# A group's four edge tiles summed at their offsets in one bank, and added to the node table at once

**Profile.** How to read it: one execution, slowest core, us unless ns; L and a number is a source line. 1 busy time by engine, 2 the same in 40 slices (tenths; PEclk the granted TensorE clock), 3 DMA queues, 4 the chain that set the end, 5 groups by cost and what they waited for, 6 DMA issues and landing times.

```text
span 986.3 us, 31634 instructions
## 1 busy us (share of the span) xinstructions
PE 886.5 (90%) x8449; PEld 768.3 (78%) x8449; DVE 831.2 (84%) x2896; ACT 535.2 (54%) x1415; POOL 657.6 (67%) x679
## 2 busy tenths in 40 slices
PE   3569999999999999999979759999999999999888
PEld 2458989888988898998967558888877877877764
DVE  7458999999999999999858779999998989999862
ACT  3335555555555555555523556666666656666551
POOL 8187777777777777777311077777777777777760
PEclk9669999999999999999979869999999999999997
DMA  5544555454545554545100112222222222222211
GB/s 104 156 99 106 118 117 120 114 116 115 117 116 116 116 114 112 114 113 115 34 1 1 34 33 49 47 46 43 46 43 45 44 45 44 44 46 44 42 25 33
DMA packets 149282, 73.66 MB, mean 75 GB/s; under 512 B 109441, under 2 KB 137553, under 8 KB 149241
## 3 DMA queue, kind: packets, MB, share of 16 engines
q1 hardware_dynamic: 127961, 40.37, 18.5%
q0 software_dynamic: 21280, 32.80, 15.0%
HBM read 68.91 MB, written 4.14 MB: 74 GB/s over the span
## 4 chain that ended last, share of the span: by engine, by line
DVE 35%; issue 21%; POOL 21%; PE 14%; DVEq 5%; ACT 2%; DMA 1%; SPq 1%; POOLq 1%; ACTq 0%
POOL kv L527 21%; DVE acc L1294 6%; DVE ff_space L1269 5%; DVE columns L1269 5%; DVE alpha L1328 4%; DVE prod L1320 3%; DVE acc L1491 2%; PE ps_spare L670 2%; DVE ff_space L1436 2%; DVEq L1286 2%; DVE vals L1337 1%; PE ps_edge L821 1%; DVE columns L1436 1%; PE ps_edge L642 1%; DVE collect L1279 1%
## 5 line engine op out<-in xcount | busy, mean ns | idle before, releaser
L527 POOL DMA_INDIRECT kv<-kv_table,idx x338 | 329.8, 976 | 122.9 <-issue 97.6
L527 POOL DMA_INDIRECT kv<-h_table,idx x312 | 298.6, 957 | 125.5 <-issue 93.6
L1294 DVE TENSOR_TENSOR acc<-acc,ps_sum 68x128 f32 x416 | 118.2, 284 | 30.4 <-issue 15.0
L821 PE MATMUL ps_edge<-kv_sb,ff_space 125*128 125x192 bf16 x1300 | 118.3, 249 | 17.5 <-ACT kv_sb L1082 10.8
L821 PEld LDWEIGHTS ps_edge<-kv_sb,ff_space 125*128 125x128 bf16 x1300 | 109.9, 99 | 28.9 <-issue 11.7
L1101 ACT ACTIVATE apart<-iota_w,minus_rel 128x128 bf16<-128x128 f32 x416 | 131.3, 386 | 0.0
L1491 DVE TENSOR_TENSOR acc<-acc,ps_sum 64x128 f32 x416 | 118.6, 285 | 14.8 <-PE ps_sum L845 1.3
L734 PE MATMUL ps_sum<-collect,vals 128*68 128x128 f32 x832 | 113.3, 279 | 16.3 <-DVE vals L1337 16.3
L821 PE MATMUL ps_edge<-kv_sb,columns 125*128 125x192 bf16 x1300 | 115.9, 246 | 7.0 <-DVE columns L1436 7.0
L821 PEld LDWEIGHTS ps_edge<-kv_sb,columns 125*128 125x128 bf16 x1300 | 108.0, 98 | 17.3 <-DVE columns L1436 11.3
L642 PE MATMUL ps_edge<-qwin,spread 128*128 128x64 f32 x832 | 106.8, 272 | 13.4 <-DMA qwin<-q_table 13.2
(11 more groups left out here) (236 smaller groups left out, 1428.9 us busy)
## 6 DMA issues: line engine op xcount, KB each, us to landing
drow<-rel_table SPq DMA_DIRECT2D x104, 128.0 KB
qwin<-q_table SPq DMA_DIRECT2D x416, 32.0 KB
ea<-in_eaT SPq DMA_DIRECT2D x416, 16.0 KB
kv<-kv_table,idx POOLq DMA_INDIRECT x338
kv<-h_table,idx POOLq DMA_INDIRECT x312
idx<-in_srcg SPq DMA_DIRECT2D x208, 2.0 KB
out<-h_sb SPq DMA_DIRECT2D x6, 125.0 KB
kv_table<-kv_sb SPq DMA_DIRECT2D x1, 728.0 KB
```

Of the source, the lines that this page charges most:

```text
L527: pool.indirect_dma_start(out=kv[b][:, j, 0:width], out_offset=None, in_=table, in_offset=bass.IndirectOffsetOnAxis(ap=idx[b][:, j:j + 1], ...
L821: last = nc.tensor.matmul(bank[:, 0:PIECES3 * D], hot[b // BATCH][:, t, (b % BATCH) * P:(b % BATCH + 1) * P], h_pieces[:, t, :, :].rearran ...
L1294: nc.vector.tensor_tensor(window, window, ps_sum[b % 2][0:VD, j * P:(j + 1) * P], ALU.add).then_inc(added, 1)
```

**Old kernel.**

| what | value |
|---|---|
| time, median of 3 runs (lowest, highest) | 989.69 us (988.13, 990.13) |
| the profiled execution: time, span | 988.12 us, 986.3 us |
| busy share of the span: PE, PEld, DVE, ACT, POOL | 90%, 78%, 84%, 54%, 67% |
| busy share from 100 to 400 us: PE, DVE, ACT, POOL | 97%, 92%, 55%, 76% |
| granted TensorE clock from 100 to 480 us | 1.00 |
| gathers of the first edge stage, first to last | 44.4 to 478.3 us |
| weighted values of the last group made at | 503.1 us |

**Task.**

```python
xn = layernorm(x)
Q, K, V = xn @ w_q, xn @ w_k, xn @ w_v          # 4 heads of 16
a_exp = exp((Q[row] * K[col]).sum(-1) / sqrt(16))
denom = segment_sum(a_exp, row, N)
a = a_exp / (denom[row] + 1e-16)
out = segment_sum(V[col] * a[:, :, None], row, N)
```

**Change tried.** TensorE first clears the group's whole bank (512 columns) by a bf16 product with zeros, then accumulates the four tiles' products into it, each at the distance of its first node from the first tile's; it loads three such distances per group into registers. VectorE adds 512 columns of the bank to `acc` in one operation, at one address, after two one-hots; before, the one-hots stood between the four adds. The weights of the turn are widened from 64 to 128 columns and the inner dimension of the projection from 64 to 128 rows, with zeros in the rows that count.

```diff
-        wqkv_sb = sb("wqkv_sb", [D, 3 * D])
+        zeros_b = zeros[:, :].bitcast(BF16)
+        wqkv_wide = sb("wqkv_wide", [P, 3 * D])
+        wqkv_sb = wqkv_wide[0:D, :]
...
-        turned_sb = x1_flat[0:D, 0:P]
-        picked_sb = x1_flat[:, P:P + PIECES3 * D // 2].bitcast(BF16)
+        turned_sb = x1_flat[:, 0:P]
+        picked_wide = x1_flat[:, P:2 * P].bitcast(BF16)
+        picked_sb = picked_wide[:, 0:PIECES3 * D]
...
-        acc = sb("acc", [P, ACC_COLS])
+        acc = sb("acc", [P, N + G * P])
+        shift_i = sb("shift_i", [1, GROUPS, G], I32)
...
-        turned_ps = ps_spare[1][0:D, 0:P]
+        turned_ps = ps_spare[1][:, 0:P]
...
+            def load_shifts(group):
+
+                _, shifts = nc.values_load_multi_w_load_instructions(
+                    shift_i[0:1, :, :].rearrange("p g j -> p (g j)")[:, bass.ds(group * G + 1, G - 1)],
+                    engines=[ET.PE], min_val=0, max_val=(G - 1) * P,
+                    skip_runtime_bounds_check_because="each tile holds an edge of every node that it spans, so it "
+                                                      "spans at most 128 nodes and the next begins within 128")
+                return shifts
+
+            def clear_sums(bank):
+
+                nc.tensor.matmul(bank[0:VD, :], zeros_b[:, 0:VD],
+                                 ident_b[:, :].unsqueeze(1).to_broadcast([P, G, P]), start=True, stop=False)
...
-                    ins = nc.tensor.matmul(turned_ps, picked_sb[:, k * D:(k + 1) * D], ident_b[:, :],
+                    ins = nc.tensor.matmul(turned_ps, picked_wide[:, k * D:(k + 2) * D], ident_b[:, :],
...
-                nc.tensor.matmul(projected_ps, turned_sb, wqkv_sb[:, D:3 * D], start=True, stop=True
+                nc.tensor.matmul(projected_ps, turned_sb, wqkv_wide[:, D:3 * D], start=True, stop=True
...
+                    shifts = load_shifts(group)
+                    if not (first and b < 2):
+
+                        pe.wait_ge(added, group - 1)
+                    clear_sums(ps_sum[b % 2])
                     pe.wait_ge(vals_made, group + 1)
                     pe.wait_ge(weights_made, group + 1)
                     pe.wait_ge(collect_made, group + 1)
-                    if not (first and b < 2):
-
-                        pe.wait_ge(added, G * (group - 1))
                     for j in range(G):
-                        last = nc.tensor.matmul(ps_sum[b % 2][0:VD, j * P:(j + 1) * P], vals[b % 2][:, j, :],
-                                                collect[b % 2][:, j, :], start=True, stop=True)
+                        at = bass.ds(shifts[j - 1], P) if j else slice(0, P)
+                        last = nc.tensor.matmul(ps_sum[b % 2][0:VD, at], vals[b % 2][:, j, :],
+                                                collect[b % 2][:, j, :], start=False, stop=j == G - 1)
                     last.then_inc(summed, 1)
...
-                nc.scalar.activation(turned_sb, turned_ps, ACT.Identity, bias=cols_sb[:, 1:2], scale=cols_sb[:, 0:1]
+                nc.scalar.activation(turned_sb[0:D, :], turned_ps[0:D, :], ACT.Identity, bias=cols_sb[:, 1:2], scale=cols_sb[:, 0:1]
...
+            nc.vector.memset(wqkv_wide[D:P, :], 0.0)
+            nc.vector.memset(turned_sb[D:P, :], 0.0)
+            nc.vector.memset(picked_wide[:, PIECES3 * D:], 0.0)
...
+            starts = base_i[0:1, :].rearrange("p (g j) -> p g j", j=G)
+            nc.vector.tensor_tensor(shift_i[:, :, :], starts, starts[:, :, 0:1].to_broadcast([1, GROUPS, G]),
+                                    ALU.subtract).then_inc(windows_made, 1)
...
-            def add_windows0(group, b, none_before, between):
-
-                _, bases = nc.values_load_multi_w_load_instructions(
-                    base_i[0:1, bass.ds(group * G, G)], engines=[ET.DVE], min_val=0, max_val=N - 1,
+            def add_window(group, b, none_before):
+
+                _, (base,) = nc.values_load_multi_w_load_instructions(
+                    base_i[0:1, bass.ds(group * G, 1)], engines=[ET.DVE], min_val=0, max_val=N - 1,
                     skip_runtime_bounds_check_because="dst is a node's number, the first of a tile never padding")
                 dve.wait_ge(summed, group + 1)
-                for j in range(G):
-                    if not (none_before and j == 0):
-                        dve.wait_ge(added, group * G + j)
-                    window = acc[0:VD, bass.ds(bases[j], P)]
-                    nc.vector.tensor_tensor(window, window, ps_sum[b % 2][0:VD, j * P:(j + 1) * P],
-                                            ALU.add).then_inc(added, 1)
-                    between(1)
+                if not none_before:
+                    dve.wait_ge(added, group)
+                window = acc[0:VD, bass.ds(base, G * P)]
+                nc.vector.tensor_tensor(window, window, ps_sum[b % 2][0:VD, :], ALU.add).then_inc(added, 1)
...
                     if not (first and b == 0):
-                        add_windows0(group - 1, (b - 1) % 2, first and b == 1, one_hots)
+                        one_hots(2)
+                        add_window(group - 1, (b - 1) % 2, first and b == 1)
                     one_hots(NT)
```

More of the change, by code:

```diff
@@ L729, in edges0 @@
                     pe.wait_ge(collect_made, group + 1)
-                    if not (first and b < 2):
-                        pe.wait_ge(added, G * (group - 1))
                     for j in range(G):
-                        last = nc.tensor.matmul(ps_sum[b % 2][0:VD, j * P:(j + 1) * P], vals[b % 2][:, j, :],
-                                                collect[b % 2][:, j, :], start=True, stop=True)
+                        at = bass.ds(shifts[j - 1], P) if j else slice(0, P)
+                        last = nc.tensor.matmul(ps_sum[b % 2][0:VD, at], vals[b % 2][:, j, :],
+                                                collect[b % 2][:, j, :], start=False, stop=j == G - 1)
                     last.then_inc(summed, 1)
             emptied(last_of("qkv", 1))
+            pe.wait_ge(windows_made, 3)
             rounds(pe, edges0)
             keep_warm(WARM_UPS["den"])
-            pe.wait_ge(added, G * GROUPS)
+            pe.wait_ge(added, GROUPS)
             for half in range(2):
@@ L1254, in _ @@
             dve.wait_ge(emptied_dve, last_of("qkv", 1)[2])
-            dve.wait_ge(windows_made, 2)
+            starts = base_i[0:1, :].rearrange("p (g j) -> p g j", j=G)
+            nc.vector.tensor_tensor(shift_i[:, :, :], starts, starts[:, :, 0:1].to_broadcast([1, GROUPS, G]),
+                                    ALU.subtract).then_inc(windows_made, 1)
+            dve.wait_ge(windows_made, 3)
             link(nc.vector.tensor_copy(positions, iota_w[:, :]))
@@ L1356, in _ @@
             rounds(dve, edges0)
-            add_windows0(GROUPS - 1, (RING - 1) % 2, False, lambda count: None)
+            add_window(GROUPS - 1, (RING - 1) % 2, False)
             for half in range(2):
@@ L1365, in _ @@
                                          ).then_inc(emptied_dve, 1)
-            dve.wait_ge(added, G * GROUPS)
+            dve.wait_ge(added, GROUPS)
             for half in range(2):
```

**After the run.** Faster: a run takes 2.4% less time than it did.

| | median | lowest, highest |
|---|---|---|
| before | 988.91 us | 987.47, 990.13 (4 runs) |
| after | 965.36 us | 961.48, 966.98 (4 runs) |

The ratio is 0.9762, 95% interval 0.9737 to 0.9786. The change is faster by 23.5 us, more than twice the 11 us forecast, and just outside the range.

A forecast was written before the change was run, and what follows sets the result against it. The prediction took VectorE and TensorE as both nearly full in the first edge stage, with TensorE deciding after the change; clearing and lost stalls cancel, leaving 10 us of waiting plus a little: 989.7 - 11 = 979 us, range 966 to 991.

The forecast's parts named there:

- the 11 us forecast: First edge stage: predicted whole gain, 10 us of waiting for VectorE plus a little for a smaller gap ahead of the turn.
- VectorE's relief hands the pace to TensorE: First edge stage: VectorE should need about 3.8 us per group instead of about 4.2, so TensorE decides.
- The register load on TensorE: Offset load not hidden behind queued products: up to 0.34 us per group, 35 us in all, about 1005 us; slower 0.19.
- a clearing product and stalls of 25 us each that cancel: TensorE, first edge stage: some 25 us of added clearing against 25 us of stalls lost.
- 10 us of waiting for VectorE: First edge stage: of TensorE's wait for VectorE's weighted values, 10 us was expected back.
- the 14.5 us that the waits showed for TensorE's products: TensorE's only regular wait, for VectorE's weighted values, 14.5 us over the whole first edge stage.
- The clearing product was put at 25 us: TensorE's added product of 512 columns: at most 0.26 us per group, some 25 us in all.
- The 99 ns that the forecast scaled by columns: Time at which 192-column TensorE products were said to follow one another; basis for the clearing product's 0.26 us.
- The stalls: TensorE idle ahead of sums and projection, at changes between narrow and full products: 0.24 us per group, 25 us; most should go.
- the 13.1 us of "issue" idle time ahead of the sums: TensorE time ahead of the sums with no visible wait, 13.1 us over 82 groups, counted among the gaps padding removes.
- no limit before: GpSimd's gathers are not the limit: they run ahead through a ring of eight and sometimes wait for VectorE.

**Why the prediction was too small.**

The main cause of the gain is VectorE's shorter work: VectorE set the pace, and with its single add of 512 columns alone the kernel took 970.7 us, 18.8 us less than the 989.5 us of the kernel before in the same series. TensorE, which also nearly filled a group's time, sets the pace from there. The clearing product and the offsets, which put the sums in their places, take most of that gain back: with them, and without the padding, the kernel took 986.7 us. The padding gives it back and more, 965.4 us. Per group, from group 8 to 72 of 104, these are 4.18 us before, 4.02 with the single add, 4.20 with clearing and offsets as well, and 3.92 with all. Padding alone, with the four adds kept, made the kernel slower, 995.5 us: VectorE still set the pace, and TensorE's clock dropped at times. So the padding is worth 21.4 us beside the other parts, and nothing without them.

Point by point:

- That VectorE's relief hands the pace to TensorE: right, up to about group 72. After the change VectorE waits 38.1 us for TensorE's picks, where it had hardly waited.
- The register load on TensorE, named as the way to a slower kernel: did not come. The clearing product behind it starts without idle time (0.0 us ahead of 86 of them).
- What failed is the sum: a clearing product and stalls of 25 us each that cancel, and 10 us of waiting for VectorE as what is left. All three terms were off. The wait for VectorE was put at 10 us; the single add alone brought (4.18 - 4.02) x 104 = 17 us by the pace, 18.8 us by the kernel's time. The forecast took less than the 14.5 us that the waits showed for TensorE's products, and gave no reason for the rest; a little more came back than that view names.
- The clearing product was put at 25 us and cost (4.20 - 4.02) x 104 = 19 us, offsets included. The 99 ns that the forecast scaled by columns is not the spacing of the 192-column products by which TensorE picks x: it is the mean time of one weight load, and these overlap. 25 such products took 2.23 us, which is 0.08 us apart; by that, 512 columns are an estimated 0.22 us and not 0.26 (which would be 27 us over 104 groups, not 25). The products of the sums began 0.21 us behind the clearing product, and were 0.05 us shorter than before.
- The stalls, read as gaps at changes between narrow products (the turn with 64 columns, the projection with 64 rows) and full ones, were put at 25 us and gave (4.20 - 3.92) x 104 = 29 us. That the size was near is luck, as part of the reading behind it was wrong: the 13.1 us of "issue" idle time ahead of the sums were counted as such a gap. They were in the main TensorE waiting for VectorE, which the forecast's 10 us already stood for: with the single add alone the 19.3 us of all idle time there fell to 8.4 us, and with the padding alone the "issue" part grew to 34.0 us. The real gaps stand ahead of the projection and the turn (7.6 and 8.1 us idle over 340 us before, 0.0 and 0.5 us after) and ahead of the full product that follows them (8.0 us idle ahead of the clearing product with narrow products, 0.0 us with padded ones): 0.29 us per group. So clearing and padding do not cancel: they leave 10 us of gain at these paces.
- By these paces the sum is -17 + 19 - 29 = -27 us. GpSimd's gathers took some of that back: they were rightly read as no limit before, but the forecast counted all 104 groups alike and did not ask where a faster kernel meets them. They end at 478.3 us before and 478.7 us after. The work behind the last gather shrank from 24.6 to 2.9 us, and the groups slowed to the gathers' 4.07 us once the buffered ones were used up: 20.5 us had been gained by group 72, and 21.3 us at the end. Without the clearing product in all but the first groups, TensorE had some 19 us less to do, and the kernel gained only 8 us (957.1 us); there too the last group followed the last gather by 2.5 us.

The Trainium skill says under "TensorEngine Tiling (Array Packing)", section "Key Properties", that changing the tiling mode drains TensorE. The traces agree in kind: idle time ahead of projection and turn (7.6 and 8.1 us before) is there in every kernel with 64 rows or columns in them, and gone (0.0 and 0.5 us) in every one where both are full. That the narrow products run in another mode than the full ones is an inference; no run here tests it apart from the padding.

**What to carry to other kernels.**

When two engines are both nearly full, take a change apart by the pace of each: the pace is the larger of the two needs, so the parts' gains do not add, and a part that gains nothing alone (or loses, as the padding did) can be worth nearly the whole gain beside others, here 21.4 of 23.5 us. Idle time labelled "issue" on a weight load is not yet a stall of the engine; see whether it goes away when the producer is made faster. And ask of every buffered stream how long the work behind its last transfer is: that run-out, here 24.6 us, is about what a faster consumer can win while the transfers keep their pace.

**What the runs showed of the hardware that was not expected.**

With the padding alone TensorE was busy 91% of 100 to 400 us instead of 97%, and its granted clock averaged 0.97 instead of 1.00, falling from the 2.4 GHz level to the 1.2 GHz level for a part of three stretches; groups across such a stretch took 4.40 us instead of 4.19. Over its ten runs the time broadly falls as the mean granted clock rises, from 997.8 us at 0.935 to 989.0 us at 0.952. Idle time alone does not explain which stretches: others with as much of it, as 124 to 132 us (5.92 of 8 us busy), kept the full clock. The Trainium skill puts the gate down to how busy the engine has lately been ("TensorE: Matmul & The Clock Gate", section "Part 1: The HAM clock gate"); these rows agree in direction, the drops from 100 to 400 us coming in the kernel whose TensorE idles most (91% busy, 97% or more in the others).

In the changed kernel one gather of about 1.52 us instead of 0.94 comes every 15.7 us, four groups, from 117 to 336 us; without the clearing product there are two of about 1.36 us in the whole stage behind 61 us, in the kernel before there are none, and with the single add alone there is one of 1.52 us every 32.1 us, eight groups, from 118 to 439 us. What holds such a gather was not tried.
